# A recommendation tower on one core: loads reordered, ScalarE's copies rearranged, and unread products in the last three units

### What does this kernel compute?

```python
e = jnp.stack([tbl_0[ids[:, 0]], ..., tbl_25[ids[:, 25]]], axis=1)        # 2048 x 26 x 128
sd = jnp.einsum('bfd,bd->bf', e, dense)
ss = jnp.einsum('bfd,bgd->bfg', e, e)
pairs = ss[:, iu, ju]                                                    # iu, ju = triu_indices(26, k=1)
z = jnp.concatenate([dense, sd, pairs], axis=1)
h = jnp.concatenate([z, dense], axis=1)                                  # 2048 x 607
h = jnp.maximum(h @ W_top1 + b_top1, 0.0)                                # 512
h = jnp.maximum(h @ W_top2 + b_top2, 0.0)                                # 256
y = h @ W_top3                                                           # 2048 x 1
```

### What was edited?

- The ids of the gathers are loaded in two parts, the first tile's alone first; row numbers, counting row and identity are issued from ScalarE's queue instead of SyncE's; table 1 no longer waits for the row numbers.
- The weights of the first layer are issued after the last table has landed, those of the second and third layer after the tables' low parts; the ids of lookups 9 and 10 are issued ahead of them.
- In the opening the copies of turned groups stand one table earlier on ScalarE, and one table later on VectorE.
- In every second unit `place_fixed(b)` stands in the unit itself, behind the copy of the last turned group, instead of at the end of the unit before; in those units ScalarE moves two of the four slot parts and VectorE the other two (before: three and one).
- In the last three units five products of 128x128 by 256 columns into `found`, which nothing reads, stand on TensorE before the wait for moved slots.

```diff
         def by_act(v):
-            return range(0, 3 if v < NP - 2 else 2)
+            return range(0, 3 if v < NP - 2 and v % 2 == 0 else 2)
         def by_dve(v):
-            return range(3 if v < NP - 2 else 2, 4)
+            return range(3 if v < NP - 2 and v % 2 == 0 else 2, 4)
...
-            sp.dma_start(index_all[:], gather_ids.rearrange("(n p) g -> p n g", p=128)).then_inc(index_loaded, 16)
+            index = gather_ids.rearrange("(n p) g -> p n g", p=128)
+            sp.dma_start(index_all[:, 0:1], index[:, 0:1]).then_inc(index_loaded, 16)
+
+            sp.dma_start(ids_row[0:NO, N_IDS - 1, :], one_hot_ids[0, :, 0:SET]).then_inc(first_ids_loaded, 16)
             load_table(sp, 0)
-
-            sp.dma_start(ids_row[0:NO, N_IDS - 1, :], one_hot_ids[0, :, 0:SET]).then_inc(first_ids_loaded, 16)
-            sp.dma_start(ident[:], identity).then_inc(first_ids_loaded, 16)
-            sp.dma_start(row_no[:, 0:OH_CHUNKS], row_numbers).then_inc(row_numbers_loaded, 16)
-            sp.dma_start(counting[:], row_numbers.rearrange("p c -> (p c)")[None, 0:max(CHUNKS)]
-                         .to_broadcast([128, max(CHUNKS)])).then_inc(row_numbers_loaded, 16)
-            sp.wait_ge(row_numbers_loaded, 32)
+            sp.dma_start(index_all[:, 1:NT], index[:, 1:NT]).then_inc(more_index_loaded, 16)
             load_table(sp, 1)
             for k in range(2, NO):
                 sp.wait_ge(table_loaded[k - 2], 16)
                 load_table(sp, k)
             sp.dma_start(mask[:], over_mask).then_inc(consts_loaded, 16)
+            load_ids(NO)
             sp.dma_start(dense_t[:, 0:SET], x_t[:, 0:SET]).then_inc(dense_loaded, 16)
+            load_ids(NO + 1)
+
+            sp.wait_ge(table_loaded[NO - 1], 16)
+            load_ids(NO + 2)
             sp.dma_start(w1d[:], w_top1[0:D, :]).then_inc(weights_loaded, 16)
             sp.dma_start(b1[:], b1_cols).then_inc(weights_loaded, 16)
             sp.dma_start(w1p[:], w1_pairs.rearrange("c p h -> p c h")).then_inc(weights_loaded, 16)
+
+            sp.wait_ge(low_ready, NO)
+            sp.dma_start(w1d_last, w_top1[w_top1.shape[0] - D:w_top1.shape[0], :]).then_inc(weights_loaded, 16)
+            sp.dma_start(dense_t[:, SET:B], x_t[:, SET:B]).then_inc(dense_all_loaded, 16)
             sp.dma_start(w2[:], w_top2.rearrange("(k p) h -> p k h", p=128)).then_inc(weights_loaded, 16)
             sp.dma_start(b2[:], b2_cols).then_inc(weights_loaded, 16)
             sp.dma_start(w3[:], w3_cols).then_inc(weights_loaded, 16)
-            load_ids(NO)
-            load_ids(NO + 1)
-
-            sp.wait_ge(low_ready, NO)
-            sp.dma_start(w1d_last, w_top1[w_top1.shape[0] - D:w_top1.shape[0], :]).then_inc(weights_loaded, 16)
-            sp.dma_start(dense_t[:, SET:B], x_t[:, SET:B]).then_inc(dense_all_loaded, 16)
-            load_ids(NO + 2)
...
+            def stay_busy(n):
+                for _ in range(n):
+                    nc.tensor.matmul(found[0][:, 0:H2], w2[:, 0, 0:128], w2[:, 0, :], start=True, stop=True)
...
             def first_layer(v, parts):
...
                 for c in parts:
                     dense_product(c)
                     if c == 0:
+                        if v >= NP - 2:
+                            stay_busy(5)
                         pe.wait_ge(moved_act, v + 1)
                         pe.wait_ge(moved_dve, v + 1)
...
         def _(act):
...
+            act.dma_start(row_no[:, 0:OH_CHUNKS], row_numbers).then_inc(row_numbers_loaded, 16)
+            act.dma_start(counting[:], row_numbers.rearrange("p c -> (p c)")[None, 0:max(CHUNKS)]
+                          .to_broadcast([128, max(CHUNKS)])).then_inc(row_numbers_loaded, 16)
+            act.dma_start(ident[:], identity).then_inc(first_ids_loaded, 16)
...
+                if k == 4:
+                    keep_turned(0, 0)
+                if k == 6:
+                    keep_turned(0, 2)
                 if k + 3 < NO:
                     split_high(k + 3)
-                if k == 5:
-                    keep_turned(0, 0)
-                if k == 7:
-                    keep_turned(0, 2)
...
             for u in range(NP - 1):
...
                 if u > 0:
                     keep_turned(a, 4)
+                if u > 0 and u % 2 == 0:
+                    place_fixed(b)
+                if u > 0:
                     move_slots(u - 1, 0)
                     move_slots(u - 1, 1)
                 keep_lookups_at(u, "turn_a4")
-                if u > 0:
+                if u % 2 == 1:
                     move_slots(u - 1, 2)
...
-                if u < NP - 2:
+                if u % 2 == 0 and u < NP - 2:
                     place_fixed(b + 2)
...
         def _(dve):
...
                 one_hots(FIRST[k], FIRST[k + 1])
-                if k == 5:
+                if k == 6:
                     keep_turned(0, 1)
-                if k == 7:
+                if k == NO - 1:
                     keep_turned(0, 3)
```

More of the change, by code:

```diff
@@ L188, in build @@
         index_loaded = sem("index_loaded")
+        more_index_loaded = sem("more_index_loaded")
         row_numbers_loaded = sem("row_numbers_loaded")
@@ L313, in _ @@
             for tile in range(NT):
+                if tile == 1:
+                    pool.wait_ge(more_index_loaded, 16)
                 for g in range(N_GROUPS):
```

### What did one profiled run look like?

One profiled execution on the slowest core, in us unless ns is written; L12 is line 12 of the kernel. 1 busy time (PEld: TensorE's weight loads), 2 busy tenths in 40 slices (PEclk: granted clock), 3 DMA queues, 4 the chain that ended last, 5 costly groups with the idle time before them and its releaser, 6 DMA issues.

```text
span 403.9 us, 12542 instructions
## 1 busy us (share of the span) xinstructions
PE 341.9 (85%) x5521; PEld 274.0 (68%) x5521; DVE 205.7 (51%) x480; ACT 167.3 (41%) x346; POOL 281.4 (70%) x285
## 2 busy tenths in 40 slices
PE   0599747998999979999999699999997798684946
PEld 0477535786788757877888578877885576564836
DVE  0699626785947364557646364667542221413221
ACT  1344332434732473246525551556136624723131
POOL 5778777727777777777777777777777777777000
PEclk9999868999999989999999889999999599899778
DMA  4454865423322322233433323332112222222000
GB/s 100 128 161 150 207 188 162 124 67 84 97 80 75 81 79 73 80 81 83 99 80 74 80 58 76 100 78 80 50 54 55 54 55 55 52 54 54 15 3 1
DMA packets 18410, 33.57 MB, mean 83 GB/s; under 512 B 7879, under 2 KB 8519, under 8 KB 18357
## 3 DMA queue, kind: packets, MB, share of 16 engines
q0 software_dynamic: 8704, 17.84, 17.5%
q1 hardware_dynamic: 9654, 14.95, 12.7%
HBM read 32.77 MB, written 0.01 MB: 81 GB/s over the span
## 4 chain that ended last, share of the span: by engine, by line
PE 72%; DMA 13%; ACT 8%; issue 4%; DVE 1%; SPq 1%; ACTq 0%
PE found L338 15%; PE found L340 14%; PE gram L373 12%; PE acc L408 12%; DMA table<-in_tbl 11%; PE acc L418 7%; PE turned L359 7%; PE acc L393 4%; ACT zpairs L576 3%; DMA counting<-in_row_numbers 2%; ACT embed L544 2%; ACT embed L557 1%; ACT dense_t L603 1%; ACT embed L543 1%; ACT slots L570 0%
## 5 line engine op out<-in xcount | busy, mean ns | idle before, releaser
L321 POOL DMA_INDIRECT gathered<-in_tbl,index_all x272 | 280.3, 1031 | 92.0 <-issue 80.5
L733 DVE TENSOR_SCALAR onehot<-ids_row,row_no 125x512 fp32r<-125x512 int32 (+1 forms) x296 | 132.7, 493 | 24.1 <-PE found L340 23.1
L338 PE MATMUL found<-onehot,high 125*128 125x512 f32 x296 | 133.0, 449 | 8.5 <-DVE onehot L733 8.5
L340 PE MATMUL found<-onehot,low 125*128 125x512 f32 x296 | 122.2, 413 | 0.0
L338 PEld LDWEIGHTS found<-onehot,high 125*128 125x128 f32 x296 | 59.6, 201 | 21.7 <-issue 6.3
L340 PEld LDWEIGHTS found<-onehot,low 125*128 125x128 f32 x296 | 59.6, 201 | 9.9
L373 PEld LDWEIGHTS gram<-embed 128*32 128x32 f32 x4096 | 44.6, 110 | 27.4 <-issue 25.9
L373 PE MATMUL gram<-embed 128*32 128x27 f32 x4096 | 52.7, 196 | 12.1 <-issue 6.3
L408 PE MATMUL acc<-zpairs,w1p 128*128 128x256 f32 (+1 forms) x216 | 54.4, 395 | 9.7 <-ACT zpairs L576 9.7
L359 PE MATMUL turned<-ident,gathered 128*128 128x128 f32 x272 | 45.2, 286 | 16.6 <-ACT embed L544 16.6
L408 PEld LDWEIGHTS acc<-zpairs,w1p 128*128 128x128 f32 x216 | 43.3, 222 | 16.3 <-ACT zpairs L576 11.3
(11 more groups left out here) (34 smaller groups left out, 156.0 us busy)
## 6 DMA issues: line engine op xcount, KB each, us to landing
ids_row<-in_one_hot_ids SPq DMA_DIRECT2D x27, 256.0 KB, 3.4
gathered<-in_tbl,index_all POOLq DMA_INDIRECT x272
table<-in_tbl SPq DMA_DIRECT2D x8, 500.0 KB
w1p<-in_w_pairs SPq DMA_DIRECT2D x1, 768.0 KB, 13.2
dense_t<-in_x_t SPq DMA_DIRECT2D x1, 768.0 KB, 4.5
table<-in_tbl SPq DMA_DIRECT2D x1, 625.0 KB
w<-in_w_top SPq DMA_DIRECT2D x1, 512.0 KB, 13.5
dense_t<-in_x_t SPq DMA_DIRECT2D x1, 256.0 KB, 16.6
```

The costliest lines, as they stand in the source:

```text
L321: nc.gpsimd.indirect_dma_start(gathered[:, tile % 2, r, :], None, tables[GATHERED[r]], bass.IndirectOffsetOnAxis(ap=index_all[:, tile, r:r ...
L338: nc.tensor.matmul(found[q % 2][:], high[k][:, c, :], onehot[:, step % RING, :], start=(c == 0), stop=False)
L340: nc.tensor.matmul(found[q % 2][:], low[k][:, c, :], onehot[:, step % RING, :], start=False, stop=(c == CHUNKS[k] - 1)).then_inc(onehot_us ...
L733: nc.vector.tensor_scalar(onehot[:, step % RING, :], ids, row_no[0:OH_K, row:row + 1], None, ALU.is_equal).then_inc(onehot_ready, 1)
```

### What were the times without the change?

| | us |
|---|---|
| median of 3 runs (404.57 to 412.04) | 408.24 |
| the profiled execution's own time | 405.74 |
| its span | 403.9 |
| TensorE matmul busy (PE) | 341.9 (85%) |
| GpSimd busy (POOL) | 281.4 (70%) |
| VectorE busy (DVE) | 205.7 (51%) |
| ScalarE busy (ACT) | 167.3 (41%) |

### What was expected?

The prediction saw three bounds: the opening's table loads, mid-kernel waits between engines, and the tail's 0.50 clock. TensorE's terms sum to 18 us, limited by GpSimd's gathers; 16 us off gave 392 us, 8 in 10 between 385 and 401.

### Faster or slower?

Change in run time: -3.0%.

| | before | after |
|---|---|---|
| median, us | 408.69 (4 runs, 404.57 to 412.04) | 398.31 (4 runs, 393.99 to 406.11) |
| ratio after to before | | 0.9697, 95% interval 0.9625 to 0.977 |
| the profiled execution's time / span, us | 405.74 / 403.9 | 393.99 / 392.2 |
| mean granted TensorE clock | 0.936 | 0.956 |
| matmul busy, us | 341.9 | 341.5 |

The kernel became 3% faster.

A forecast was written before the change was run, and what follows sets the result against it.

The forecast's parts named there:

- the 16 us: Whole kernel: the saving the prediction took off the time before, giving 392 us.
- TensorE's own terms: Opening about 10 us, middle perhaps 6 us, products in the last unit 2 us; their sum is 18 us.
- the bound by the gathers: GpSimd's limit: beyond the opening's 10 us, TensorE can use only the last unit's 2 us and most of 9 us.
- The opening ends about 10 us sooner.: Opening: constant's wait 2 us, last table's landing about 5 us, moved copies of turned groups some 3 us.
- 2 us for the small constant: Opening's table chain: table 1 no longer issued after a small constant that took 7.20 us, worth some 2 us.
- where I had put 5: Opening: the last table, which took 16.57 us with weights beside it, lands about 5 us sooner.
- I had put 3: Opening: moving copies of turned groups that hold back one-hots and low parts saves some 3 us.
- Moving place_fixed takes 6 us out of the waits for turned copies.: Mid-kernel: moving it from the end of every second unit takes perhaps 6 of TensorE's 16.6 us waiting for ScalarE.
- GpSimd can end its gathers about 10 us sooner.: Gathers: they end sooner only by 9.4 us of waiting for TensorE and perhaps 1 us of a smaller first index.
- TensorE can also use most of the 9 us by which its last turn trails the last gather.: Kernel's end: TensorE's last turn, at 383.65 us, trails the last gather by 9 us, most of it usable.
- Waits for rows would halve the clock again: Strongest counter-case: turns wait for rows, clock falls to 0.50, products overrun the 3 us wait; about 410 us, no faster.
- The products are worth 2 us in the last unit, in the others partly hidden.: Tail: unread products fill a 3 us wait and keep the clock up, worth 2 us in the last unit.

### Why the time fell by 12 us and not by 16

The main cause has two parts. First, the opening ended 13 to 14.5 us sooner, but GpSimd's unbroken row of gathers let only 6 us of that lead through: TensorE was 18.7 us ahead of the old kernel at tile 8 and 6.0 us at tile 14, with 11.4 us of new waits for gathered rows in between. With 14 of 272 gathers left out those waits went, the lead at tile 14 was 17.5 us, and the span fell from 392.2 to 380.1 us; the same edit to the kernel before moved nothing that the runs resolve (ratio 0.9964, 0.9909 to 1.0019). Second, the unread products let the layers in the tail begin at 2.4 GHz, worth 5.1 us there: the stretch from tile 14 to the end took 54.0 us with them and 59.1 us without, at a mean granted clock of 0.94 and 0.86.

That the time came near the forecast is partly luck. Opening and middle were to give 14 of the 16 us and gave 6.0 us (tile 14); the products were to give 2 us and the tail became 5.7 us shorter. Two misses of opposite sign stand in the sum. The 16 us also follow from no sum of the terms: TensorE's own terms make 18, and the bound by the gathers, 10 plus 2 plus most of 9, is no lower, so the 2 us taken off have no term behind them.

Point by point:

- *The opening ends about 10 us sooner.* The direction was right and the size too small: the first Gram product came 14.5 us sooner, and tile 1 13.0 us. The table loads gave 5.3 us of it, the last one landing at 51.3 instead of 56.6 us: 1.6 us up to the landing of the one before it in the chain, where I had put 2 us for the small constant, and 3.7 us in the last load itself, where I had put 5. That load is the largest (625 KB, the others 500), so not all of its 16.57 us was the weights beside it. The mis-sized term is the order on VectorE and ScalarE. The old kernel let VectorE wait for a turned group before it formed the last table's low part, 8.8 us after that table had landed; now the low part comes 1.3 us after it. That is 7.5 us, and I had put 3. These parts are read off the two chains; no run separates the loads from the order.
- *Moving place_fixed takes 6 us out of the waits for turned copies.* They fell from 16.6 to 2.9 us; of the 16.6 us 10.8 lay between 80 and 345 us, the rest in the opening. But the saving mostly changed into waits for rows. With the old middle put back into the changed kernel, waits for copies and rows together stayed the same (14.8 against 14.3 us), and the stretch from tile 1 to 14 grew by only 3.3 us, which is within what executions of one kernel differ by; with 14 gathers left out of both it grew by 10.5 us.
- *GpSimd can end its gathers about 10 us sooner.* This term was mis-sized: it ended them 7.2 us sooner. It lost nearly all the waits that it could lose (8.2 us for TensorE, 1.4 us for the index), but 2.3 us went to longer gathers and to the time between them.
- *TensorE can also use most of the 9 us by which its last turn trails the last gather.* This is the step that failed. It used 3.7 us: its last turn came 9.3 us after the last gather's end before (383.65 against 374.3 us) and 5.6 us after it now (372.7 against 367.1 us). I had measured the slack between the two engines at the end of the kernel, where it is largest: in the tail TensorE stands in the chain of moved slots and layers while the gathers run on. Where TensorE takes rows fastest, the slack was used up long before. Before the change the turn of tile 8's last group began 11.3 us after its last gather had ended, but that of tile 13's only 2.5 us after it (334.38 against 331.88 us). After the change it is 1.6 us for both, which is as soon as the rows have landed. So at tile 13 only 0.9 us of slack could be used beyond the 7.2 us by which the gathers came sooner, and that stood in the trace of before. The last wait for rows ends at 326 us, for the last group of tile 13, with two tiles still to come. The 3.7 us at the end came mostly from the products in the tail: without them the last turn came 8.4 us after the last gather's end. With the 0.8 us by which the rest behind the last turn became shorter, the sum is 7.2 + 3.7 + 0.8 = 11.7 us. The chain of waits of after at tile 13 (start, length, what):

```profile
322.50 0.94 POOL gathered L323
...
323.75 2.50 DMA gathered<-in_tbl,index_all
...
326.29 0.92 PE turned L361 x3
...
327.29 0.60 ACT embed L553
```

  The last gather of the tile starts at 323.75 us, its rows land 2.50 us later, and the turn starts 0.04 us after that. Ahead of it the chain is gathers back to back, from 300 us on.
- *Waits for rows would halve the clock again* was the strongest way to no gain at all, with turns that wait for rows and products that overrun the wait before the layers. The fall of the clock does happen, and it took a part of the gain, though not all of it. Two waits for rows, of 1.4 and 3.2 us, end at 301.4 and 305.1 us, and these are after's windows around them:

```profile
300.00:304.00 4.00, 0.55 (x4) 0.31 (x3) 1.91 (x5) 0.48 (x1) 3.06 (x4) 0.79 0.19 49
304.00:308.00 4.00, 2.15 (x92) 1.77 (x92) 1.43 (x5) 1.93 (x3) 3.09 (x4) 0.50 0.25 59
308.00:312.00 4.00, 2.20 (x60) 1.37 (x50) 0.00 (x0) 3.89 (x10) 3.08 (x4) 0.50 0.25 61
312.00:316.00 4.00, 4.00 (x10) 3.20 (x11) 0.58 (x2) 0.65 (x2) 3.04 (x4) 0.50 0.21 53
```

  TensorE is busy 0.55 us in four, and the clock goes to 0.50 and stays there while it is busy again. The Trainium skill, "TensorE: Matmul & The Clock Gate", section "HAM oscillation — how this bites in real kernels", describes a kernel in which the matmuls after each wait for a DMA start at the lower clock. The trace agrees at these waits, and not at every one: around the 2.6 us wait for rows that ends at 262.6 us the granted clock stayed at 1.00. Waits for copies had done the same before the change, with 0.50 from 314.6 to 324.8 us behind a wait of 3.5 us for ScalarE. From tile 8 to tile 14 the mean granted clock fell from 0.93 to 0.89, and matmuls took 4.0 us more (109.8 against 105.8 us). So of the 12.7 us of lead lost there 4.0 us are matmuls at the lower clock, and 8.7 us are idle time; with 14 gathers left out the clock was 0.99 there. The five products did not overrun their wait, but they came close: they took 2.32 us in the first two units of the tail, and 2.74 us in the last, where they began at the 0.50 clock and ended at 382.72 us, 0.08 us before the layer's first product.
- *The products are worth 2 us in the last unit, in the others partly hidden.* The last unit, from the slots' copy to the end, takes 12.7 us with them and took 15.1 us without them in the changed kernel, so 2.4 us (14.4 us before the change). The unit before it, from the slots' copy to the next turn, takes 10.6 us instead of 12.2 us. The rest of the 5.1 us stands in the first of the three. The size for the last unit was nearly right; to count nothing for the others was too careful.

The time of 398.31 us lies in the range of 385 to 401, and nearer to its upper end.

### What carries over to other kernels?

When one engine gains a lead, ask who feeds it and how far that one is ahead at every stage, not at the end: a producer that never pauses (here 272 gathers of 0.94 us and 0.30 us of issue each) caps the gain, and shows before the change as an engine with 9 us of waiting in 360, and as 2.5 us, of which the landing of the rows takes 1.6, from a tile's last gather to the turn that needs it. That closest place is where to read how far a consumer can gain. To test such a cap, give the producer less to do in both kernels: it moved the new one by 12.1 us and the old one by nothing that ten runs resolve. Where TensorE must wait a known 3 us for a copy chain and matmuls follow at once, try matmuls into a PSUM tile that nobody reads, few enough to end before the wait does. Here they delayed nothing (3.3 us from the slots' copy to the first product with and without them), and the tail became 5.1 us shorter.

### What did the runs show of the hardware?

The two levels of the granted clock are seen directly in one pair of rows: six equal matmuls of the first layer took 1.28 us at 0.50 (1.2 GHz) and 0.67 us at 1.00 (2.4 GHz). The products changed the level there: without them, with 0.26 us of matmuls between 384 and 386 us, the windows from 384 and 386 us show 0.53 and 0.50, and with them the clock rises while they run (0.80 and 1.00 in the windows from 380 and 382 us).

An indirect gather of 128 rows of 512 bytes occupied GpSimd for 0.94 us (median), and 0.30 us more passed before the next, in all eight traces; with some longer ones among them the mean was 1.33 us a gather (281.7 and 81.4 us over 272), 363 of the 392 us. The Trainium skill, "DMA: Bandwidth & Descriptors", section "Issuing engine by pattern", gives indirect transfers to GpSimd. The trace agrees: all 272 gathers of after are issued there. On the chain of waits of after, rows landed 2.50 and 3.50 us after their gather had started.

Single executions of one kernel spread by more than the parts studied here: the kernel before took 403.60 to 410.43 us in thirteen runs on one chip. Where the stretches at the 0.50 clock fall differs from run to run, and that is my guess at the reason. It wasn't tested, and the mean clock alone doesn't order these runs: spans of 401.8 and 405.7 us had 0.949 and 0.954.
